# Cross-attention to feed-forward: two bank pairs for the last scores, rows turned earlier, last scaling on Vector

**Profiler page.** The page is one execution under the profiler, slowest core; times in us unless marked ns, Lnnn a source line. Parts: engine busy times, 40 slices in busy tenths (PEclk is TensorE's granted clock), DMA queues, the critical chain, the costliest instruction groups (busy, mean ns, idle before and its releaser), DMA issues.

```text
span 1101.7 us, 25335 instructions
## 1 busy us (share of the span) xinstructions
PE 1014.1 (92%) x9636; PEld 773.2 (70%) x9636; DVE 799.5 (73%) x1447; ACT 672.4 (61%) x1220; POOL 622.1 (56%) x604
## 2 busy tenths in 40 slices
PE   4689999999999999999998789999999998699996
PEld 4577778888888888888876567766767765344443
DVE  6578776656666566677767667878887866799995
ACT  5544654544545454455576258777777756688785
POOL 2664675657656567565678445645454535555552
PEclk9789999999999999999999989999999998899999
DMA  9125452424232332424466678687887642000001
GB/s 340 71 98 209 180 206 103 166 91 153 95 136 103 130 119 111 154 103 179 157 229 160 165 169 188 174 192 180 181 191 171 132 101 58 10 30 29 30 30 39
DMA packets 51145, 147.69 MB, mean 134 GB/s; under 512 B 10448, under 2 KB 24272, under 8 KB 39760
## 3 DMA queue, kind: packets, MB, share of 16 engines
q1 hardware_dynamic: 42432, 87.32, 29.6%
q0 software_dynamic: 8064, 58.72, 14.4%
q10 hardware_dynamic: 528, 0.00, 0.0%
HBM read 120.46 MB, written 25.17 MB: 132 GB/s over the span
## 4 chain that ended last, share of the span: by engine, by line
PE 56%; issue 11%; DVE 11%; POOL 9%; DMA 6%; ACT 5%; SPq 1%; POOLq 0%; DVEq 0%; ACTq 0%
PE Qb L233 4%; PE Qb L235 4%; PE Qb L234 4%; PE XY L1078 4%; PE Yb L318 4%; PE Yb L320 4%; PE Yb L319 4%; POOL x_hg L1485 3%; DMA x_K<-k_parts 3%; PE Sm L1016 3%; PE Se L1024 3%; PE Sm L1024 3%; PE Se L1016 2%; DVE a_turned L702 2%; POOL a_ql L570 2%
## 5 line engine op out<-in xcount | busy, mean ns | idle before, releaser
L1654 DVE TENSOR_REDUCE x_mx<-Sm 128x4 f32<-128x768 f32 x128 | 122.3, 955 | 63.2 <-PE Sm L1024 62.2
L233 PE MATMUL Qb<-a_xTh,WqH 128*128 128x256 f32 x512 | 147.0, 287 | 3.9 <-DVE a_vl L762 3.7
L234 PE MATMUL Qb<-a_xTl,WqH 128*128 128x256 f32 x512 | 146.3, 286 | 0.0
L235 PE MATMUL Qb<-a_xTh,WqL 128*128 128x256 f32 x512 | 146.2, 285 | 0.0
L588 POOL TENSOR_TENSOR a_pr<-a_pr_plain,a_ph 128x512 fp32r<-128x512 f32 x64 | 83.5, 1305 | 104.4 <-ACT a_ph L403 104.4
L702 DVE TENSOR_TENSOR a_turned<-Qb,sinS 64x512 f32<-64x512 f32 (+1 forms) x144 | 94.9, 659 | 60.0 <-PE Qb L235 43.7
L570 POOL TENSOR_TENSOR a_ql<-a_rot,a_qh 128x512 fp32r<-128x512 f32 x64 | 84.0, 1317 | 95.8 <-ACT a_qh L423 95.6
L415 ACT ACTIVATE Lb<-Lb 128x512 f32<-128x512 f32 x64 | 37.2, 582 | 164.2 <-PE Ob L305 164.2
L1252 ACT ACTIVATE x_ex<-Se 128x768 f32<-128x768 f32 x128 | 103.9, 812 | 52.9 <-PE Se L1024 52.7
L318 PE MATMUL Yb<-a_WoH,a_oH 128*128 128x512 f32 x256 | 103.8, 405 | 2.8 <-POOL a_oN L566 2.7
L233 PEld LDWEIGHTS Qb<-a_xTh,WqH 128*128 128x128 f32 x512 | 99.6, 194 | 7.7 <-issue 3.2
(11 more groups left out here) (211 smaller groups left out, 2805.0 us busy)
## 6 DMA issues: line engine op xcount, KB each, us to landing
a_WoH<-wo_parts POOLq DMA_DIRECT2D x28, 1024.0 KB, 5.2
a_WoL<-wo_parts POOLq DMA_DIRECT2D x28, 1024.0 KB, 7.1
x_K<-k_parts SPq DMA_DIRECT2D x32, 256.0 KB, 7.6
q_parts<-x_qp SPq DMA_DIRECT2D x16, 384.0 KB, 3.0
k_parts<-x_kp SPq DMA_DIRECT2D x16, 384.0 KB, 3.6
x_Q<-q_parts SPq DMA_DIRECT2D x16, 384.0 KB, 5.5
a_w_stage<-in_gateT SPq DMA_DIRECT2D x8, 704.0 KB, 4.1
x_w_stage<-in_gateT SPq DMA_DIRECT2D x8, 704.0 KB, 4.8
```

Of the source, the lines that this page charges most:

```text
L233: pe.matmul(out, w_hi(k), xTh[:, k, :], start=(k == 0), stop=False)
L234: pe.matmul(out, w_hi(k), xTl[:, k, :], start=False, stop=False)
L235: mm = pe.matmul(out, w_lo(k), xTh[:, k, :], start=False, stop=(k == KD - 1))
L1654: dve.tensor_reduce(mx[:, half, at:at + 4].rearrange("p (j a) -> p j a", j=2), Sm[:, :, 0:2 * WIN].rearrange("p j (a c) -> p j a c", a=2), ...
```

**Old kernel.**

- median of 3 runs: 1099.83 us (1099.63 to 1100.88)
- profiled execution, its time: 1103.72 us
- profiled execution, its span: 1101.7 us
- PE busy: 1014.1 us (92%)
- DVE busy: 799.5 us (73%)
- ACT busy: 672.4 us (61%)
- POOL busy: 622.1 us (56%)

**Task.**

```python
# cross part: n=16 batches, E=128 (input rows), T=512 (columns), H=8 heads, band of 64
scores = einsum('bhqd,bhkd->bhqk', q, k) / sqrt(d)           # |q - k| <= 64 only
o = softmax(scores) @ v                                      # per head
o = o @ w_out.T + b_out
out = einsum('nit,io->not', relu(o.T) * encodings, w_ct) + b_ct
x = x + out
# feed-forward part, each row by itself, on layernorm(x)
xq = quant8(rms_norm(x, g1))        # scaled by its row's largest magnitude, rounded
gate, up = split(xq @ ternary(gate_w).T)                     # 512 -> 2 * 1408
h = gate * sigmoid(gate) * up
x = x + quant8(rms_norm(h, g2)) @ ternary(down_w).T
```

**Change tried.** The last batch of the cross part gets its own order of units (`LAST`), and its shifted scores go alternately to Se and Sm. The products with the last values come in two calls of four tiles. The statistics behind the row scales are evaluated for the first 12 batches together (`FIRST = B - 4`; 13 before), and ahead of the last maxima. Rows of batches 0 and 1 are turned ahead of the last products of batches B-2 and B-1. The scaling of the last batch (`oU * rl`) goes from GpSimd to Vector. ScalarE's and TensorE's calls of the seam are written out in a new order.

```diff
--- before.py
+++ after.py
@@ -840,7 +840,7 @@
 KEYS_END = 88
 
 
-FIRST = B - 3
+FIRST = B - 4
 
 XH = 8
 XD = P // XH
@@ -861,6 +861,8 @@
 K_RUNS = ((0, 0, 1), (1, 0, 1), (2, 0, 2), (4, 1, 2))
 
 RING = 6
+
+LAST = (0, 2, 1, 3, 4, 6, 5, 7)
 
 VALUE_TILES = ((0, 1, 2), (3, 4, 5), (6, 7))
 
@@ -1045,6 +1047,24 @@
             wait(pe, ex_ready, SLOTS * b + s)
             unit(Se, SHIFTED, s, K[b % 3], Q[b % 3]).then_inc(se_full, 1)
 
+        def last_scores(i):
+            b = B - 1
+            if i % 4 == 0:
+                wait(pe, m_in[i // 4], M_IN * B)
+            if i == 0:
+                wait(pe, k_ones, len(K))
+                wait(pe, ex_ready, SLOTS * b)
+            elif i == 1:
+                wait(pe, mx_ready, SLOTS * B)
+            else:
+                wait(pe, ex_ready, SLOTS * b + i - 1)
+            unit((Se, Sm)[i % 2], SHIFTED, LAST[i], K[b % 3], Q[b % 3]).then_inc(se_full, 1)
+
+        def last_values(tiles):
+            b = B - 1
+            wait(pe, ex_ready, SLOTS * b + 6 if tiles[0] == 0 else SLOTS * B)
+            value_tiles(b, tiles)
+
         def maxima_turned(b, half):
             wait(pe, mx_ready, SLOTS * b + 4 * half + 4)
             pe.matmul(Bb[0:32, 0:TS], mx[:, half, 16:48], t["ident"][:, 0:TS], start=True, stop=False)
@@ -1070,6 +1090,9 @@
                 wait(pe, ex_ready, SLOTS * b + SLOTS - 1)
             else:
                 wait(pe, ex_ready, SLOTS * (b + 1))
+            value_tiles(b, tiles)
+
+        def value_tiles(b, tiles):
             for tile in tiles:
                 lo, hi = window(tile)
                 at = tile * WIN + lo - (tile - 1) * TS
@@ -1096,7 +1119,7 @@
             wait(pe, x_new, b)
             wait(pe, y_ready, b + 1)
             if b >= B - 2:
-                wait(pe, xqT_ready, b - B + 3)
+                wait(pe, xqT_ready, b - B + 4)
             pe.matmul(Ab[:, :], wct[:, :], gate[:, :], start=True, stop=True).then_inc(wct_full, 1)
 
         def rows_values(b):
@@ -1167,8 +1190,6 @@
             wait(pe, h_ready, n - 1)
             if n == 0:
                 wait(pe, w_clipped, len(PIECES))
-                wait(pe, mx_ready, SLOTS * B)
-            if n == 1:
                 wait(pe, ex_ready, SLOTS * B)
             for bank, at in ((Gb[n % 2], 0), (Ub[n % 2], F)):
                 for k in range(KD):
@@ -1189,7 +1210,7 @@
         def rows_turned(b):
             wait(pe, xq_ready, b + 1)
             wait(pe, xqT_ready, b)
-            wait(pe, x_new, min(B, B - 2 + b))
+            wait(pe, x_new, min(B, B - 2 + max(0, b - 1)))
             for k in range(KD):
                 mm = pe.transpose(T1[:, k * P:(k + 1) * P], xq[:, k * P:(k + 1) * P], t["ident_b"][:, :])
             mm.then_inc(t1_full, 1)
@@ -1221,23 +1242,32 @@
         first["tensor"](pe, beside)
         for s in range(5, SLOTS):
             maximum_scores(0, s)
-        for b in range(0, B):
+        for b in range(0, B - 1):
             step(b)
-        for tiles in VALUE_TILES:
-            values(B - 1, tiles)
+        wait(pe, m_rest, 2 * B - 1)
+        maxima_turned(B - 1, 1)
+        for i in range(SLOTS):
+            last_scores(i)
+            if i < len(VALUE_TILES):
+                values(B - 2, VALUE_TILES[i])
+            if i == 2:
+                out_product(B - 3)
+        last_product(B - 3)
+        last_values((0, 1, 2, 3))
+        last_values((4, 5, 6, 7))
         rows_turned(0)
         gate_up(0, 0)
+        rows_turned(1)
+        gate_up(0, 1)
         out_product(B - 2)
-        gate_up(0, 1)
+        gate_up(0, 2)
         last_product(B - 2)
-        rows_turned(1)
-        gate_up(0, 2)
+        gate_up(1, 0)
         out_product(B - 1)
-        gate_up(1, 0)
         gate_up(1, 1)
+        rows_turned(2)
+        gate_up(1, 2)
         last_product(B - 1)
-        gate_up(1, 2)
-        rows_turned(2)
         hidden_turned(0)
         for b in range(2, B + 2):
             ffn_step(b)
@@ -1251,6 +1281,14 @@
                 wait(act, pv_full, b)
             act.activation(ex[:, (PAIRS * b + p) % RING, 4 * hf * WIN:4 * (hf + 1) * WIN].rearrange("p (j c) -> p j c", j=2),
                            Se[:, :, 0:2 * WIN], ACT.Exp, scale=XD ** -0.5).then_inc(ex_ready, 1)
+
+        def last_exponentials(i):
+            b, (p, hf) = B - 1, divmod(LAST[i], 2)
+            wait(act, se_full, SLOTS * b + i + 1)
+            if i == 4:
+                wait(act, pv_full, b)
+            act.activation(ex[:, (PAIRS * b + p) % RING, 4 * hf * WIN:4 * (hf + 1) * WIN].rearrange("p (j c) -> p j c", j=2),
+                           (Se, Sm)[i % 2][:, :, 0:2 * WIN], ACT.Exp, scale=XD ** -0.5).then_inc(ex_ready, 1)
 
         def maxima_high(b, half):
             wait(act, t_full, 2 * b + half + 1)
@@ -1406,19 +1444,44 @@
 
         first["scalar"](act, beside)
         maxima_high(0, 0)
-        for b in range(0, B):
+        for b in range(0, B - 1):
             step(b)
+        maxima_high(B - 1, 1)
+        for i in range(SLOTS):
+            last_exponentials(i)
+            if i == 2:
+                values_copied(B - 2)
+            if i == 3:
+                gated(B - 3)
+            if i == 5:
+                logarithms(B - 2)
         rows_rounded(0)
+        reciprocals(B - 2)
         values_copied(B - 1)
         rows_copied(0)
+        rows_rounded(1)
         logarithms(B - 1)
+        rows_copied(1)
+        reciprocals(B - 1)
+        act.preload_act_table(ACT.Silu)
+        silu_chunk(0, 0)
         gated(B - 2)
-        reciprocals(B - 1)
-        rows_rounded(1)
-        act.preload_act_table(ACT.Silu)
-        ffn_step(0)
+        squares(0, 0)
+        rows_rounded(2)
+        silu_chunk(0, 1)
+        silu_chunk(0, 2)
+        squares(0, 1)
+        squares(0, 2)
+        silu_chunk(1, 0)
         gated(B - 1)
-        for b in range(1, B + 2):
+        squares(1, 0)
+        hidden_rounded(0)
+        rows_rounded(3)
+        silu_chunk(1, 1)
+        rows_copied(2)
+        silu_chunk(1, 2)
+        squares(1, 1)
+        for b in range(2, B + 2):
             ffn_step(b)
 
     @block.gpsimd
@@ -1561,10 +1624,9 @@
         scaled(B - 2)
         merged(B - 2)
         row_factor(0)
+        row_factor(1)
+        merged(B - 1)
         gated(B - 2)
-        scaled(B - 1)
-        merged(B - 1)
-        row_factor(1)
         for b in range(0, B + 2):
             ffn_step(b)
 
@@ -1700,6 +1762,10 @@
             for hh in range(2):
                 ins = dve.stream_shuffle(rl[:, hh, :], oU[:, hh, :], [XD * (1 - hh) + i % XD for i in range(32)])
             ins.then_inc(sums_ready, 1)
+
+        def last_scaled():
+            wait(dve, rl_ready, 2 * B)
+            dve.tensor_tensor(oU[:, :, :], oU[:, :, :], rl[:, :, :], ALU.mult).then_inc(oU_scaled, 1)
 
         def step(b):
             for s in range(SLOTS):
@@ -1861,9 +1927,9 @@
                 hidden_quantised(b - 1)
             if real(b):
                 hidden(b, 1)
-            if b == 1:
-                residual(B - 1)
-                statistics(B - 1)
+            if b == 0:
+                residual(B - 2)
+                statistics(B - 2)
             if real(b + 2):
                 rows_quantised(b + 2)
             if real(b):
@@ -1871,6 +1937,9 @@
                 hidden(b, 2)
                 hidden_maximum(b, 1)
                 first_squares(b)
+            if b == 1:
+                residual(B - 1)
+                statistics(B - 1)
             if real(b + 3):
                 rows_weighted(b + 3)
             if b == 2:
@@ -1954,25 +2023,24 @@
                 second_variances(1, EARLY, B)
             if b == 5:
                 second_scales(1, EARLY, B)
+        variances(0, FIRST)
         maxima_rest(B - 1, 1)
         residual(B - 4)
         statistics(B - 4)
-        variances(0, FIRST)
         variances_again(1, 0, FIRST)
         sums(B - 2)
         scales(2, 0, FIRST)
         rows_weighted(0)
         rows_scale(0)
+        residual(B - 3)
         rows_quantised(0)
-        residual(B - 3)
         rows_weighted(1)
         rows_scale(1)
-        statistics(B - 3)
         sums(B - 1)
         rows_quantised(1)
         rows_weighted(2)
-        residual(B - 2)
-        statistics(B - 2)
+        statistics(B - 3)
+        last_scaled()
         for b in range(0, B + 2):
             ffn_step(b)
```

**After the run.** Run time stayed within half a per cent, down by 0.3%.

Twenty runs of each kernel gave 1097.37 us (1094.73 to 1099.31) for the changed one and 1100.66 us (1098.03 to 1105.01) for the one before: a ratio of 0.997, with a 95% interval of 0.9962 to 0.9978. The change takes 3.3 us off, between 2.4 and 4.2.

A forecast was written before the change was run, and what follows sets the result against it. PE and DVE bound the feed-forward blocks, so only their start moves: first hidden product 5 us earlier, 4 to 4.6 us left at the third batch after DVE's take-back; 1099.8 - 4.3 = 1095.5 us, range 1093.0 to 1098.7.

The forecast's parts named there:

- Two bank pairs take away some 4 us of TensorE: Last batch's scores and exponentials: a second bank pair removes about four waits of PE for ACT, some 4 us.
- The copy of the last values still waits for GpSimd's merge: Last batch: copy waits for GpSimd's scaling (2.35) and merge (1.35) of the batch before; first gate-and-up product 1.8 us earlier.
- The larger part comes behind it: Behind first gate-and-up product: rows turned first, residual later, last scaling on DVE; first hidden product 5 us earlier in all.
- the payment: Between first hidden products: DVE takes something back for scaling, residual and statistics, leaving 4 to 4.6 us at the third batch.
- Scaling on Vector, 1.2 us for 2.35: Last batch's scaling, moved from GpSimd to DVE, takes an estimated 1.2 us instead of 2.35.
- The forecast for the slower end: Last values' copy hangs on late reciprocals; GpSimd chain slips 6 us, residuals cost DVE slots: about 1102 us; slower 0.05.

**Why the prediction was right, and where it was not.**

The forecast was 1095.5 us out of 1099.8, 4.3 us faster, in a range of 1093.0 to 1098.7. Measured were 1097.37 against 1100.66, 3.3 us faster (2.4 to 4.2), and by the seam in the traces 4.0 us. Direction and size held; the division of the gain among the parts of the change did not. That the total came near is in part luck: the forecast gave the new order a part that was not there, and gave the second bank pair too little (1.8 us at the first gate-and-up product, where that pair put into the kernel before by itself brought 3.5).

Marks in this part are microseconds from the start of the last product of batch B-4 in the same trace, which stands in work that the change leaves alone.

**Main cause.** The gain comes from the second bank pair for the last batch's shifted scores. Put into the old kernel alone, it gave 1097.76 us against 1100.9 (ratio 0.9968, 0.9954 to 0.9983); the changed kernel with that part alone taken out took 1102.95 us (ratio 1.0015, 1.0000 to 1.0030). Before, TensorE lost 4.0 us in four waits for ScalarE to read the one pair, and had the last values at mark 21.2. With the second pair alone it lost 1.9 us and had them at 17.7, and the first block of the feed-forward part was added to X 4.1 us sooner.

**"Two bank pairs take away some 4 us of TensorE" counted too much wait and left out the clock.** The changed kernel waits 0.9 us at this place, 3.1 less than the kernel before, and 2.8 less than the changed kernel with one pair. Beside the waits stands the clock. With one pair the granted clock was 0.58 behind the stretch with waits (0.55 at that place in the kernel before, from 929 to 935 us), and last product and values took 2.08 and 4.03 us; in the changed kernel they ran at 1.00 and took 1.12 and 2.62, 2.4 us less. The section "What's actually happening" of the Trainium skill's page "TensorE: Matmul & The Clock Gate" has two levels only, 1.2 and 2.4 GHz. The traces agree: these products took 1.5 to 1.9 times as long, and stretches of 5 us showed granted clocks of 0.50 and 1.00 beside mixed ones. Only part of these 2.4 us is in the gain: with the second pair alone in the old kernel the last product still took 2.07 us and the values 3.02, 1.0 us less than with one pair in the changed kernel. The changed kernel has its last values 2.5 us sooner still (mark 15.2 against 17.7), and loses that in the next wait.

**"The copy of the last values still waits for GpSimd's merge" held for the changed kernel, though not as a thing that was there before.** In the kernel before, the copy waited for TensorE's values, and the merge had ended 4.1 us ahead of it; with the second pair alone it waited for TensorE too. With the reciprocals of batch B-2 as late as the changed kernel has them, the merge ends last. (The 2.35 and 1.35 us that the forecast took for it were read from the last batch's own scaling and merge; those of batch B-2 took 2.34 and 1.29 us.) Forecast was a first gate-and-up product 1.8 us sooner; it came 2.5 us sooner, after a wait of 4.89 us, and the copy started as the merge ended. With the reciprocals of batch B-2 moved ahead of the last exponential, merge and copy came 1.2 us sooner and the first added block too. So the change takes that much back by placing them late. The first gate-and-up product itself took 3.60 us (1.90 with the second pair alone in the old kernel), at a granted clock of 0.56 after the long wait, which the forecast had not counted.

**"The larger part comes behind it" was wrong.** This is the step that failed: it gave 3.2 of 5 us at the first hidden product to the new order of rows and residual and to the scaling on Vector. The product did come 5.0 us sooner, but the second pair alone in the old kernel brought 3.6 of these. The 1.5 us that the order added were gone by the first hidden product of the third batch (mark 48.4 against 48.3 with the second pair alone). The forecast had seen the payment: residual and statistics of batch B-2, 1.43 us, move from ahead of the first hidden product to behind it, where Vector has little time to spare, and the stretch from the first hidden product to the third batch's grew from 18.55 to 20.10 us. (That these two operations are what lengthened it is read from their place and length, and from Vector's waits, which are the same in both; they were not moved by themselves.) But it charged that to the whole gain, not to the part that causes it, and so missed that the order, as placed, pays for itself and no more. With the reciprocals sooner the same order is 1.1 us ahead of the second pair alone at the first added block.

**"Scaling on Vector, 1.2 us for 2.35" had the sizes right** (1.23 and 2.35 measured) and hardly mattered: with the scaling put back on GpSimd the third batch and everything after it came 0.3 us later.

**The forecast for the slower end** was a chain of late reciprocals that slips by 6 us. The chain is real; putting its head one exponential sooner gained 1.2 us.

What stays open: the traces give 4.0 us at the seam and the timing 3.3. The interval of the timing covers both. With one pair in the changed kernel the two differ more: it was timed 2.0 us above the kernel before (0.0 to 3.3), while its first added block came 0.5 us sooner by the marks and its end 0.4 us later. Each kernel has one trace, and the work ahead of the mark moved by 4.3 us between two kernels with the same calls up to there, so the traces order the events of the seam and do not measure the whole kernel. The new order of rows and residual was not tried by itself, without the late reciprocals and the long wait behind them.

**What to carry to other kernels.**

A gain at the hand-over of two stages counts where the next stage's fullest engine begins its steady run; a step that made the first product there sooner by moving that engine's work behind it was paid back here by the third batch. Where one bank pair makes TensorE and ScalarE take turns, price the wait and also the clock under which the next products run. When a chain gets shorter at its head, look for the step of another engine that now ends last (here a merge on GpSimd, fed by late reciprocals) before counting the whole of it.

**What the runs showed of the hardware.**

Two Vector operations took two to five times as long beside GpSimd. With the second bank pair alone put into the kernel before, GpSimd scaled from 936.38 to 938.73 and merged to 940.13; Vector's rounding of rows (xq), begun at 936.94, took 2.07 us and the weighting behind it (xg) 1.74, where they took 0.40 and 0.74 in the changed kernel with GpSimd idle. With the reciprocals of batch B-2 moved ahead of the last exponential, the same pair took 1.38 and 1.77 us while GpSimd scaled and merged. So a chain on GpSimd that is moved to an earlier time may land on Vector's work and hold it. By the section "Who interferes with whom" of the Trainium skill's page "SBUF — State Buffer", a Vector instruction with two SBUF inputs and a GpSimd instruction that reads SBUF shut each other out for a whole instruction. The weighting is of that kind, and the trace agrees within 0.2 us: its 1.77 us, from 930.11 to 931.88, end 0.54 us after the merge (931.34), and alone it takes 0.74.

The end of the span depends on the clock of its last microseconds. The last down product follows a wait of 1.44 us in every one of these traces; it took 4.23, 4.00, 4.43, 4.24 and 4.02 us in five of them, at mean granted clocks of 0.56 to 0.63, and 2.55 us in one, at 1.00. The blocks ahead of it kept one pace in all six (120.4 or 120.5 us from the first to the 15th). Single spans of this kernel can so differ by 1.4 us and more at their very end.
